# Macaron block: the sum of squares of q and k ahead of the sum of exponentials in VectorE's slot

## What was changed

In each slot VectorE sums the squares of q and k first, and then does the sum of exponentials and its reciprocal; before, these two came in the other order. Nothing is added or left out, and the other engines' lists stay as they are.

```diff
                 for s in range(B):
-                    sum_reciprocals(s)
                     if tile0 is not None:
                         squares(s)
+                    sum_reciprocals(s)
                     if s == 1:
                         gated(0)
                     if tile0 is not None:
                         normalise(s)
```

## The computation

```python
def _layer(x, wqkv, qs, ksc, wo, lg, lb, w1, b1, w2, b2):
    qkv = shift_token(x) @ wqkv
    q, k, v = to_heads(split(qkv, 3))
    q = l2norm(q) * qs                    # sum of squares over 64, then scale
    k = l2norm(k) * ksc
    q, k = rotary_xpos(q, k)
    o = local_attention(q, k, v)          # softmax over two windows of 64 keys
    x = x + o @ wo
    h = layernorm(shift_token(x)) * lg + lb
    a, g = split(h @ w1 + b1, 2)
    return x + (a * gelu(g)) @ w2 + b2

x = x + 0.5 * ffn(_layernorm(x))          # two layers
x = x + attention(_layernorm(x))
x = x + 0.5 * ffn(_layernorm(x))          # the same two layers
```

## Baseline

| | before |
|---|---|
| median of 3 runs | 2680.29 us (2676.49 to 2688.06) |
| profiled execution: time, span | 2684.95 us, 2683.1 us |
| granted TensorE clock, mean | 0.944 |
| TensorE busy | 2242.3 us, 84% |
| VectorE busy | 1772.4 us, 66% |
| ScalarE busy | 1515.0 us, 56% |
| GpSimd busy | 1045.5 us, 39% |

### Profiler output for the unedited kernel

One profiled execution on the slowest core, in us unless ns is written; L12 is line 12 of the kernel. 1 busy time (PEld: TensorE's weight loads), 2 busy tenths in 40 slices (PEclk: granted clock), 3 DMA queues, 4 the chain that ended last, 5 costly groups with the idle time before them and its releaser, 6 DMA issues. The chain is left out here.

```text
span 2683.1 us, 52514 instructions
## 1 busy us (share of the span) xinstructions
PE 2242.3 (84%) x17232; PEld 1144.8 (43%) x17232; DVE 1772.4 (66%) x2759; ACT 1515.0 (56%) x3134; POOL 1045.5 (39%) x908
## 2 busy tenths in 40 slices
PE   4788887888888676999999999768888889888876
PEld 2444444444444232444444444325444444444442
DVE  3676776667777266777777777347677667667762
ACT  4666666656666232555555555336656656665661
POOL 0666666656666111000000000017666655666650
PEclk8899999999999787999999999779999999999996
DMA  2110001111010022111111110001001011110001
GB/s 87 23 23 20 20 21 35 26 27 22 20 22 21 6 65 78 34 35 33 35 33 35 33 35 33 6 29 27 20 20 22 20 34 25 29 21 20 20 20 34
DMA packets 58213, 78.17 MB, mean 29 GB/s; under 512 B 9684, under 2 KB 28968, under 8 KB 58120
## 3 DMA queue, kind: packets, MB, share of 16 engines
q1 hardware_dynamic: 58120, 76.95, 11.2%
HBM read 34.06 MB, written 8.39 MB: 16 GB/s over the span
## 5 line engine op out<-in xcount | busy, mean ns | idle before, releaser
L1123 DVE TENSOR_REDUCE nm<-psr 128x1 f32<-128x512 f32 (+3 forms) x768 | 415.5, 555 | 155.8 <-PE psr L776 128.3
L1468 POOL TENSOR_TENSOR t<-qkn,rope_n 128x512 f32<-128x512 f32 x256 | 418.3, 1654 | 218.9 <-DVE qkn L950 218.9
L1299 ACT ACTIVATE pr<-ps,nmax 128x128 f32<-128x128 f32 x1024 | 277.9, 382 | 272.3 <-DVE nmax L978 271.9
L1455 POOL TENSOR_TENSOR pr<-pr,psum_e 128x512 f32<-128x512 f32 x256 | 262.7, 1047 | 409.5 <-DVE psum_e L936 409.5
L1419 POOL TENSOR_TENSOR rope_n<-ropec,scl 128x128 f32<-128x128 f32 x32 | 14.6, 456 | 758.8 <-DMA scl<-qkscale 758.8
L773 PE MATMUL psr<-pr,prT 96*128 96x512 bf16 (+3 forms) x768 | 256.8, 336 | 43.4 <-DVE nm L1123 31.9
L591 PE MATMUL ps<-wqkv_s,hs 128*128 128x512 f32 x512 | 258.0, 627 | 35.5 <-DMA wqkv_s<-wqkv 10.0
L636 PE MATMUL psr<-identf,pr 128*128 128x128 f32 x1024 | 165.1, 291 | 136.7 <-POOL pr L1455 94.6
L1369 ACT ACTIVATE t<-ps 128x1024 f32<-128x1024 f32 (+3 forms) x256 | 207.2, 863 | 102.1 <-PE ps L787 102.1
L933 DVE TENSOR_REDUCE psum_e<-pr 128x8 f32<-128x1024 f32 x128 | 156.1, 1219 | 149.4 <-ACT pr L1299 148.9
L787 PE MATMUL ps<-prT,pr 96*128 96x512 bf16 (+3 forms) x768 | 227.5, 331 | 0.9 <-ACT qkn L1369 0.8
(11 more groups left out here) (144 smaller groups left out, 4387.0 us busy)
## 6 DMA issues: line engine op xcount, KB each, us to landing
vprev<-vown SPq DMA_DIRECT2D x260, 128.0 KB, 2.2
prT<-scratch SPq DMA_DIRECT2D x64, 144.0 KB
pr<-scratch SPq DMA_DIRECT2D x192, 48.0 KB
wqkv_s<-wqkv SPq DMA_DIRECT2D x4, 768.0 KB, 4.3
scratch<-qT SPq DMA_DIRECT2D x24, 128.0 KB, 2.4
scratch<-oT SPq DMA_DIRECT2D x24, 128.0 KB, 2.3
prT<-stack_tail SPq DMA_DIRECT2D x64, 48.0 KB
prT<-x SPq DMA_DIRECT2D x8, 256.0 KB, 3.1
```

What stands on the lines that cost most here:

```text
L1123: dve.tensor_reduce(nm[:, u % 2, half, t:t + 1], psr[:, bank, 0:cols_n], axis=AX, op=ALU.max, negate=True).then_inc(p1_max.sem, 1)
L1299: last = act.activation(pr[:, u, j, :], ps_s[:, j // 4, (j % 4) * P:(j % 4 + 1) * P], ACT.Exp, bias=nmax[:, u, j:j + 1])
L1455: pool.tensor_tensor(half, half, psum_e[:, b % 2, 1, 4 * h:4 * h + 4].unsqueeze(2).broadcast_to([P, 4, P]), ALU.mult).then_inc(p_norm.sem, 1)
L1468: pool.tensor_tensor(dst, src, tab, ALU.mult).then_inc(t2_done.sem, 1)
```

## On the chip

Slower: a run takes 11.1% more time than it did.

| | before | after |
|---|---|---|
| median | 2678.39 us | 2981.03 us (2970.84 to 2982.72) |
| ratio | | 1.111, 95% interval 1.108 to 1.115 |
| span of the profiled execution | 2683.1 us | 2980.8 us |
| granted TensorE clock, mean | 0.944 | 0.875 |

What follows compares the result with a forecast made beforehand. Bound by local attention's ring, which no engine fills alone: slot charges of 0.35, 2.4, 0.1 and 2.0 us make 4.85 us a tile, 155 us over 32 tiles, taken as 145 for overlap: 2825 us, range 2770 to 2870.

Steps and rivals of the forecast that it cites:

- the whole ring: Local attention, every slot: a cycle across ScalarE, VectorE, GpSimd and TensorE that no engine fills alone; the sum starts its next turn.
- The delay: Local attention: GpSimd starts 2.5 us later in slot 1; slots 0 to 3 charged 0.35, 2.4, 0.1 and 2.0 us.
- its charge of 0.1 us: Slot 2: the output projection fills TensorE for 3.68 us before the transposes and hides nearly all, leaving 0.1 us.
- The speed of TensorE: TensorE's transposes, scores and gate's products behind GpSimd: the forecast charged them only the delay and gave no clock term.
- The way to not slower: All slots: the delay fills slack waits of TensorE and VectorE, slots keep their length, 2680 us; within 0.5% 0.05.
- a shorter rotation: VectorE's rotation: gets shorter because GpSimd's turn no longer falls on the same time; part of the 2680 us case.

## Looking back

### Why the prediction was half right

The prediction gave 2825 us, 145 us more than before; the kernel took 2981 us, 303 us more than the 2678 us measured beside it.

**The main cause.** VectorE's sum of exponentials now waits, behind the sum of squares, for ScalarE's squaring, which ScalarE begins only after the exponentials themselves. The idle time ahead of the two sums went from 170 to 344 us. With the sum of squares reading a constant, so that it waits for no squaring, the kernel in the new order took 2657.4 us, 0.991 of before (0.988 to 0.994): the order costs nothing by itself, the wait costs everything. The inverse norms of q and k no longer waited for the squaring in that run either, which shortened slot 0 by 1.0 us; slots 1 to 3 of the first layer were as long as before the change. The late sum sets back the whole ring (exponentials, their sum, normalisation, transposes, scores, maxima), and TensorE, idle in the meantime, goes on at half clock. Of the 303 us about 148 are the delay, 134 the clock and 14 a longer product in slot 2, as the next paragraphs work out; the remaining 7 us are the spread of the kernel before, 2678 to 2685 us from one set of runs to the next.

**The delay: right in slots 0, 1 and 3.** The prediction said that GpSimd's normalisation would start 2.5 us later in slot 1, and charged 0.35, 2.4, 0.1 and 2.0 us to the four slots for it, 4.85 us a tile and 145 us in all. Counted from the start of the exponentials that it waits for, GpSimd started at 6.35 us instead of 3.83 us in slot 1, 2.5 us later. Before:

```profile
367.10 2.17 ACT L1299 ACTIVATE pr<-ps,nmax 128x128 f32<-128x128 f32 x8
...
370.93 2.04 POOL L1455 TENSOR_TENSOR pr<-pr,psum_e 128x512 f32<-128x512 f32 x2 [5.66 <-DVE psum_e L936]
```

and after:

```profile
365.39 2.17 ACT L1299 ACTIVATE pr<-ps,nmax 128x128 f32<-128x128 f32 x8
...
371.74 2.04 POOL L1455 TENSOR_TENSOR pr<-pr,psum_e 128x512 f32<-128x512 f32 x2 [8.77 <-DVE psum_e L936]
```

With TensorE kept at work by products that nothing reads (three in slots 0 and 1, four in slot 3), and slot 2 left in its old order, the slots grew by 0.52, 2.39, 0.0 and 2.04 us, 4.95 us a tile, and the kernel took 2832.8 us against 2685.0 us before: 148 us. That this is so near to 145 us is in part luck: slot 2, in its old order, is no test of its charge of 0.1 us, and with the new order there too the kernel took 2846.7 us, 162 us over before. Nor is the split exact, since with the filling the granted clock between 300 and 900 us was 0.99 to 1.00, above the 0.97 of the kernel before.

**The speed of TensorE: wrong.** The sum charged the delay alone, so it took the transposes, products and scores behind the late normalisation at the durations that they had before; what TensorE's clock would do was put at nothing, without a reason. But the delay is idle time on TensorE: 4.04 us ahead of the transposes in slot 3, where it was 1.08 us. Behind it the granted clock was 0.50, the 1.2 GHz level, for 4.85 us; four transposes took 1.11 instead of 0.65 us, the product of the variance 1.92 instead of 1.02 us, the mask 1.06 instead of 0.59 us, and all of these stand in the ring ahead of the scores. With the products that nothing reads as filling, the clock between 300 and 900 us was 1.00 instead of 0.86 and the kernel took 2846.7 us instead of 2981.0 us. This step is worth 134 us, or 4.7 us a tile in the first layer (61.4 to 56.7 us), and it is the one that failed. A row read beforehand had shown it: in slot 0 of the kernel before, four transposes behind 1.44 us of idle time took 1.12 us, where the same four took 0.65 us in slots 1 and 3. The granted clock from there to the scores, 257.95 to 261.30 us, was 0.52, and that slot took 13.96 us instead of 12.43 us.

**Slot 2: a missed term.** The prediction held that the output projection hides the delay in slot 2. It does for the transposes, which took 1.20 us instead of 1.04 us. But GpSimd, later with the normalisation, was later with its product with the sines too, and this now ran at the same time as VectorE's product with the cosines, which took 2.21 us instead of 1.23 us ahead of the maxima (in the second layer it had already taken 1.63 us before). With slot 2 alone put back to the old order, TensorE filled in both, the slot lost 1.0 us in the first layer and 0.55 us in the second, and the median fell by 14 us, from 2846.7 to 2832.8 us, though the two intervals meet.

**The way to not slower.** The prediction named a shorter rotation as what might save the time. VectorE's product with the cosines did get shorter in slot 3 (2.30 to 2.06 us) and, in those tiles where it had been long, in slot 0 (2.31 to 1.77 us; in other tiles it had taken 1.23 us). But after the change the maxima there wait for the scores and not for it, for 3.91 us in slot 3 and 3.55 us in slot 0. Over all slots its mean rose from 1686 to 1759 ns.

**What stays open.** The slots' costs can't be told apart by swapping some of them: with the new order in slots 1 and 3 alone the kernel took 2941.2 us, and slot 0, in its old order, still grew by 1.63 us through the lower clock. Nor do the lengths of the waits alone tell when the clock falls. In the kernel before, 1.42 us of idle time ahead of slot 1's product left it at 1.00; after the change the same 1.42 us, the product, and then another 2.21 us had 0.50 behind them. And in slot 0 of the kernel before, 1.44 us ahead of the second transposes had 0.52 behind it in one tile, while in another the same four transposes took 0.63 us behind 1.56 us.

### What to carry to other kernels

In a ring of dependent engines, on an engine that works through a fixed list, put first what the next engine waits for and what is ready first; an operation that waits for something issued after the ring's own result makes the ring pay the wait. Where a delay opens idle time on TensorE, look at the granted clock of what follows, and price the work behind the wait at its duration on the lower clock as well: here that doubled the cost. Then look whether two engines that ran one after the other now run together.

### What the runs showed of the hardware

Work that nothing reads made a kernel faster than the change alone: 416 products of 512 columns, 832 matmuls in the profile, made TensorE busy for 145 us more (2558.4 us against 2413.4 us), and the time fell by 96 us; with four of them instead of seven in slot 3 it fell by 134 us. How many stand ahead of a wait counts: each product took 0.88 us, and seven of them, 6.2 us, made slot 3 0.87 us longer (13.93 us against 13.06 us) than four, which the wait hid.
